# An LSTM's output gate and cell tanh written to PSUM instead of SBUF

## What was changed

The output gate of the first half and the tanh of the cell of the second half are written to columns 504 and up of the two output-gate banks of the step's own set, one column for each step of a group, and the state products read them there. The output gate of the second half and the tanh of the cell of the first half stay in SBUF, in tiles that are now half as large.

```diff
-                og, tc = sb(sub, "og", [128, 2, KC]), sb(sub, "tc", [128, 2, KC])
+                og, tc = sb(sub, "og", [128, 2]), sb(sub, "tc", [128, 2])
...
+                def late_at(h, u, k):
+                    return p_g[h][2 + k][:, 504 + u:505 + u]
...
                             def tanh_c(k):
-                                return act.activation(tc[:, (s % 2), k:k + 1], cell[:, (s + 1) % TS, k, 5:6], ACT.Tanh)
+                                to = late_at(h, u, 1) if k else tc[:, s % 2:s % 2 + 1]
+                                return act.activation(to, cell[:, (s + 1) % TS, k, 5:6], ACT.Tanh)
                             def out_gate(k):
-                                return act.activation(og[:, (s % 2), k:k + 1], gate_at(h, u, 2 + k)[:, :, 0], ACT.Tanh)
+                                to = og[:, s % 2:s % 2 + 1] if k else late_at(h, u, 0)
+                                return act.activation(to, gate_at(h, u, 2 + k)[:, :, 0], ACT.Tanh)
...
                             def new_h(k):
-                                dve.scalar_tensor_tensor(ring[:, s, k:k + 1], og[:, (s % 2), k:k + 1], 1.0, tc[:, (s % 2), k:k + 1],
+                                gate, th = (og[:, s % 2:s % 2 + 1], late_at(h, u, 1)) if k else (late_at(h, u, 0), tc[:, s % 2:s % 2 + 1])
+                                dve.scalar_tensor_tensor(ring[:, s, k:k + 1], gate, 1.0, th,
                                                          ALU.add, ALU.mult).then_inc(l_h[turn((s + 1) % TS)[0]][k], 1)
```

More of the change, by code:

```diff
@@ L1511, in _ @@
                     act.wait_ge(l_z, 1)
-                    act.activation(tc[:, 0, :], tc[:, 1, :], ACT.Tanh)
+                    act.activation(tc[:, 0:1], tc[:, 1:2], ACT.Tanh)
                     with act.Fori(0, IT):
```

## The program it belongs to

```python
x_proj = jnp.einsum('btd,gd->btg', x, W_ih) + b_ih + b_hh
def step(carry, xp):
    h, c = carry
    gates = xp + h @ W_hh.T
    i, f, g, o = jnp.split(gates, 4, axis=-1)
    c = jax.nn.sigmoid(f) * c + jax.nn.sigmoid(i) * jnp.tanh(g)
    h = jax.nn.sigmoid(o) * jnp.tanh(c)
    return ((h, c), h)
_, hs = jax.lax.scan(step, (h0, c0), jnp.swapaxes(x_proj, 0, 1))
```

## The kernel as it stood

| what | value |
|---|---|
| time, median of 3 runs | 15123.15 us (15119.13 to 15126.68) |
| the profiled execution: its own time, its span | 15134.86 us, 15133.0 us |
| busy in the span: TensorE, VectorE, ScalarE | 85%, 45%, 46% |
| from 6000 to 14500 us: VectorE instructions, TensorE's granted clock | 30450, 1.00 |
| three successive starts of the first half's gate tanh | 9999.88, 10001.56, 10003.23 us |

### Its profile

One profiled execution on the slowest core, in us unless ns is written; L12 is line 12 of the kernel. 1 busy time (PEld: TensorE's weight loads), 2 busy tenths in 40 slices (PEclk: granted clock), 3 DMA queues, 4 the chain that ended last, 5 costly groups with the idle time before them and its releaser, 6 DMA issues. The chain is left out here.

```text
span 15133.0 us, 1967100 instructions
## 1 busy us (share of the span) xinstructions
PE 12931.8 (85%) x904808; PEld 11428.5 (76%) x904808; DVE 6867.8 (45%) x47499; ACT 6946.3 (46%) x42309; POOL 2960.0 (20%) x4500
## 2 busy tenths in 40 slices
PE   3687776877669999999999999999999999999998
PEld 2566565766558888888888888888888888888886
DVE  4755747556553333333333333333333333333335
ACT  2454544645414444444444444444444444444443
POOL 4483764737700000000000000000000000000000
PEclk7898888988889999999999999999999999999998
DMA  3342543424420000000000000000000000000000
GB/s 80 97 143 71 148 123 98 145 72 144 136 94 3 2 2 2 2 2 2 2 2 2 2 2 2 2 2 2 2 2 2 2 2 2 2 2 2 2 2 19
DMA packets 673156, 542.56 MB, mean 36 GB/s; under 512 B 537744, under 2 KB 588954, under 8 KB 660765
## 3 DMA queue, kind: packets, MB, share of 16 engines
q1 hardware_dynamic: 450480, 316.45, 7.3%
q0 software_dynamic: 221600, 223.50, 6.1%
q10 hardware_dynamic: 934, 0.99, 0.0%
HBM read 286.52 MB, written 252.14 MB: 36 GB/s over the span
## 5 line engine op out<-in xcount | busy, mean ns | idle before, releaser
L1477 PE MATMUL p_g<-ring,wh 128*32 128x16 f32 x800000 | 8204.4, 186 | 700.3 <-DVE ring L1576 613.6
L1477 PEld LDWEIGHTS p_g<-ring,wh 128*32 128x32 f32 x800000 | 7592.2, 109 | 1475.3 <-DVE ring L1576 1156.3
L1518 ACT ACTIVATE cell<-p_g 128x3 f32<-128x3 f32 x12500 | 2181.8, 175 | 5555.5 <-PE p_g L1477 5555.5
L1570 DVE CUSTOM_DVE_ANT_1 cj<-cell 128x4 f32<-128x4 f32 x12500 | 2035.0, 163 | 5664.2 <-ACT cell L1518 5664.2
L1611 POOL COPY hist<-ring 128x6 f32 x2501 | 475.7, 190 | 10377.5 <-POOLq L1610 10377.5
L1521 ACT ACTIVATE tc<-cell 128x1 f32<-128x1 f32 x12500 | 2482.6, 199 | 0.0
L422 POOL DMA_INDIRECT eb<-node_tab,eidx x1650 | 2242.1, 1359 | 622.8 <-issue 448.3
L1576 DVE SCALAR_TENSOR_TENSOR ring<-og,tc 128x1 f32<-128x1 f32 x12500 | 1998.7, 160 | 774.8 <-ACT tc L1521 2.1
L1523 ACT ACTIVATE og<-p_g 128x1 f32<-128x1 f32 x12500 | 2043.2, 169 | 2.2 <-PE p_g L1477 2.0
L1451 PE MATMUL p_g<-xq,idn 128*32 128x24 f32 (+3 forms) x80032 | 1614.7, 189 | 61.4 <-PEq L1464 15.8
L1451 PEld LDWEIGHTS p_g<-xq,idn 128*32 128x32 f32 x80032 | 1254.4, 110 | 231.7 <-issue 15.9
(11 more groups left out here) (221 smaller groups left out, 6870.7 us busy)
## 6 DMA issues: line engine op xcount, KB each, us to landing
edge_tab<-eb SPq DMA_DIRECT2D x96, 1391.1 KB
edge_tab<-eb SPq DMA_DIRECT2D x96, 758.8 KB
eb<-node_tab,eidx POOLq DMA_INDIRECT x1650
xp_tab<-xo SPq DMA_DIRECT2D x50, 500.0 KB, 2.6
xq<-xp_tab SPq DMA_DIRECT2D x1251, 8.0 KB, 1.7
xq<-xp_tab SPq DMA_DIRECT2D x1250, 12.0 KB, 1.7
x<-w_in SPq DMA_DIRECT2D x8, 1024.0 KB
out<-ot SPq DMA_DIRECT2D x25, 250.0 KB
```

Source lines behind the costliest of these rows:

```text
L1477: m = pe.matmul(to[32 * q:32 * q + 32], wh[:, k, D * q + 32 * c:D * q + 32 * c + 32], ring[:, (s - 1) % TS, k:k + 1].broadcast_to([128, w] ...
L1518: act.activation(cell[:, s, k, 0:6:2], gate_at(h, u, k)[:, :, 0], ACT.Tanh).then_inc(l_s[k], 1)
L1570: dve.tensor_tensor_reduce(cj[:, k, :].rearrange("p (a b) -> p a b", a=2), cell[:, s, k, 0:4].rearrange("p (a b) -> p a b", a=2), cell[:, ...
```

## Expected

The prediction took 6,250 sequential LSTM steps, each waiting for the previous state, to bound the kernel. Saving 15 ns a step gives 94 us, from 15,123 to about 15,030 us, range 14,930 to 15,190.

## Timing with the edit

The kernel now needs 0.91% less time.

The kernel with the change takes 14986.35 us (median of 4 runs, 14973.86 to 14993.55) against 15122.65 us before (4 runs): a ratio of 0.9909 with a 95% interval of 0.9895 to 0.9923. That is 136 us, or 136.3 / 6,250 = 21.8 ns for each LSTM step. It lies inside the range of the prediction, at somewhat more than the 94 us forecast.

A forecast was written before the change was run, and what follows sets the result against it.

The forecast's parts named there:

- 94 us forecast: Whole kernel: 6,250 LSTM steps each shortened by 15 ns, taking the time from 15,123 to about 15,030 us.
- the first half's output gate holds the step: Output gate to first state product: the product starts 30 ns after the gate, which may come up to 30 ns earlier.
- VectorE's order: First state product, 70 ns after VectorE's accumulator read: that order holds back part of 30 ns, leaving 15 ns a step.
- the second half has about 50 ns of slack: Second state product: it ends at 10002.72, before TensorE asks for that half at about 10002.82; about 50 ns of slack.
- a quarter of the 1.31 us: TensorE's recurrent products: the time it needs before asking for the second half of the state, at about 10002.82.
- PSUM is free to read for VectorE: VectorE's operand reads: no cost from PSUM, 692 ns with a PSUM operand and 692 without.
- the way to a slower kernel: State product on the path: ScalarE gains nothing, PSUM operand costs 30 ns; adds 188 us, gives 15,310 us; slower 0.23.
- ScalarE gains at most 30 ns by writing PSUM: ScalarE's tanh writes: PSUM's 30 ns shorter reading, 169 against 199 ns, taken as a bound for the writing side.

## Afterwards

### Why the time was forecast, and the mechanism was not

The main cause: in the middle of each step's products TensorE's weight loads waited about 37 ns for the second half of the state, which cost the step about 17 ns. The change makes that half end 33 ns sooner, because the tanh of its cell takes 174 ns into PSUM and took 203 into SBUF, and the product that reads it there takes 155 ns instead of 160. From a step's first recurrent weight load to the next step's first gate tanh it now takes 723 ns instead of 741. With that tanh alone in PSUM the kernel took 15022.81 us against 15125.48, 103 of the 136 us; with the output gate alone in PSUM it took 15124.38, nothing.

- **That the first half's output gate holds the step: wrong.** The prediction counted up to 30 ns for an earlier gate, of which VectorE's order would leave 15 ns a step. The gate got 4 ns shorter (167 to 163 ns). It does hold the first state product, which starts 32 to 33 ns after that tanh's end with the change and without it, and which started 4 to 6 ns sooner; VectorE's order held nothing of that back. But by itself it was lost: the pause in front of the second half's weight loads grew from 49 to 55.5 ns.
- **That the second half has about 50 ns of slack: wrong, and this is the step that failed.** The prediction took a quarter of the 1.31 us that the timeline gives for the 128 passes and put TensorE's need at 0.33 us after its start. The merged row's length holds the tail of the last matmul, about 0.18 us, and the passes do not come at one pace. The first 32 weight loads start within 234 ns (the first 212.5 ns after the first product's start, the last 446.7). The next one could have started 12 ns later; it started 49 ns later, 53 ns after the second half was written. The loads waited 37 ns where 50 ns of slack were counted. With eight of those 32 passes moved behind the wait the kernel took 15535.27 us, 66 ns a step more, so there was no slack.
- **That PSUM is free to read for VectorE: right.** The state products took 158 and 155 ns with a PSUM operand, against 160 without. So the way to a slower kernel, a product that pays 30 ns for its operand, did not come true. The Trainium skill ("Perfetto Trace Analysis", Optimizing Scalar/DVE Operations) puts VectorE's access overhead at about 60 ns for SBUF and 125 for PSUM; these one-element products do not show that in their recorded durations.
- **That ScalarE gains at most 30 ns by writing PSUM: right as a bound**, 29 ns where the operand is in SBUF and 4 where it is in PSUM. The gate's write, the one that the forecast counted on, is the second kind. The Trainium skill ("ScalarE: Activation LUTs", Step-by-step: what each stage is for) calls PSUM the lower-latency destination for ScalarE; both durations agree in direction.
- **The size, 94 us forecast against 136 measured**, came near by luck: 15 ns a step were counted for the gate, and about 17.5 of the 22.7 ns came from the second half, whose share the prediction put at nothing. Of the 33 ns by which the second half ends sooner with the whole change, the loads behind the wait start 32 ns sooner. But loads run ahead of their matmuls, and the matmuls had lost less: across the wait they lay 20.9 ns apart, against 11.7 where nothing is waited for, and the 24 behind it spread over 204 ns, against 196 with the change.
- **The gate's share.** The whole change gave 33 us more than the two parts added up (136 against 103 and 1), and the period with the tanh alone is 1658.3 ns against 1652.3 with both. Once the second half comes sooner, the loads' pause (17 ns with the tanh alone, 22 with both) hardly shows in the time from the first load to the next gate tanh, 724.2 and 723.3 ns. So the first load's start begins to count, and the gate brings it 5.3 ns forward, from 934.2 to 928.9 ns after the step's gate tanh. The intervals of the two time ratios (0.9918 to 0.9951, 0.9895 to 0.9923) overlap a little, but each of the four runs with both (14993.55 us at most) is faster than each of the four with the tanh alone (15016.70 at least). The means are of one execution each, so the size of this share is less sure than the tanh's.

### What to carry to other kernels

Where an engine consumes two inputs one after the other, measure the wait for the second from the starts of the single records: a pipelined engine whose records overlap reads as busy through a wait of 37 ns, and no list of waits names it. What such a wait costs is read from the engine's first start to its result, here 17 ns, and not from the pause alone. Don't divide a merged row's length by its count to find when an input is needed, since the row holds the last instruction's tail. And what an earlier first input is worth shows only when the second comes sooner too.

### What the runs showed of the hardware

- A one-element tanh on ScalarE took 194.5 and 202.7 ns (first and second half) from SBUF to SBUF, 174 from SBUF to PSUM (second half), 167 and 171 from PSUM to SBUF and 163 from PSUM to PSUM (first half). The two savings do not add up: writing PSUM saves 29 ns with an operand in SBUF and 4 with one in PSUM. Why the halves differ was not tested.
- On VectorE, an operand in PSUM made a one-element product of 160 ns no longer: 158 ns with the first operand there, 155 with the second.
- In all five kernels TensorE's first weight load started 52 to 54 ns after the recorded end of the VectorE product that it waited for, and a state product started 32 to 33 ns after the end of the tanh that it waited for.
- TensorE's weight loads start ahead of their matmuls, by 24 to 30 ns in the middle of a step, and that lead is made up again after a pause: it was 2 ns behind the 49 ns pause and 19 ns behind the 22 ns pause of the changed kernel. The 24 loads behind the pause spread over 179 ns in the first case and 195 in the second, their matmuls over 204 and 196. So 37 ns of waiting loads cost a step only about 17 ns. Why the loads come so much closer was not tested.
